# Transposing x1 for the feed-forward by DMA from SBUF to SBUF instead of on TensorE

## The diff under test

TensorE's transposes of x1, their PSUM tiles' evictions and the semaphores of both go. SyncE's program gets `x1_turn(half)`: for each of the four tiles, once it is normalised, four transposing DMAs of 128 x 1024 elements (256 KB) go from `res` to the four buffers of `x1t[half]`. For half 0 it stands in SyncE's queue ahead of the third residual load of half 1 (`k == 10`); for half 1 ahead of the third feed-forward bias load. TensorE waits for all sixteen transfers of a half before it reads them first, in the low-rank product `ht`.

```diff
         e.wait_ge(sem["at_ld"], 16)
-        e.wait_ge(sem["tre_v"], 8)
-        e.wait_ge(sem["tre_a"], 8)
+        e.wait_ge(sem["xta_ld"], 256)
         ht(0)
...
                 if c == 0 and half == 1:
-                    e.wait_ge(sem["tre_v"], 16)
-                    e.wait_ge(sem["tre_a"], 16)
+                    e.wait_ge(sem["xtb_ld"], 256)
                     ht(1)
...
-                            if c == 0 and half == 0:
-                                x1_transpose(16 + g * 4 + t)
...
     def sync_prog(e):
+        def x1_turn(half):
+            done = sem["xta_ld" if half == 0 else "xtb_ld"]
+            for t in range(4):
+                tile = 4 * half + t
+                e.wait_ge(sem["ap_v"], tile + 1)
+                for j in range(4):
+                    dst = x1t[half][j][:, :].rearrange(
+                        "p (c f) -> p c f", c=8)[:, :, t * 128:(t + 1) * 128]
+                    e.dma_start_transpose(
+                        dst, res[tile][:, j * 1024:(j + 1) * 1024]
+                    ).then_inc(done, 16)
...
         for k in range(16):
             half, c = k // 8, k % 8
+            if k == 10:
+                e.wait_ge(sem["o_t"], NU)
+                x1_turn(0)
             if k >= 2:
                 e.wait_ge(sem["pj_v"], 4 * (k - 1))
...
         for c in range(NCH):
+            if c == 2:
+                x1_turn(1)
             if c < 2:
```

More of the change, by code:

```diff
@@ L225, in build_nc @@
     sem = {n: nc.alloc_semaphore(n) for n in (
-        "const_ld", "wk0_ld", "wk1_ld", "wv0_ld", "wv1_ld",
+        "const_ld", "xta_ld", "xtb_ld", "wk0_ld", "wk1_ld", "wv0_ld", "wv1_ld",
         "wo0_ld", "wo1_ld", "at_ld", "xn0_ld", "xn1_ld", "bi0_ld", "bi1_ld",
@@ L370, in attn_out @@
             mm.then_inc(sem["o_t"], 1)
[L372 to L388, removed]
         e.wait_ge(sem["const_ld"], 128)
@@ L447, in tensor_prog @@
                 attn_out(O_AT[G])
-            if G_PJ1 <= G < G_PJ1 + 16:
-                x1_transpose(G - G_PJ1)
         def ht(half):
@@ L588, in rstd_chain @@
                          bias=0.0, scale=-0.5).then_inc(sem["rs_a"], 1)
[L590 to L597, removed]
         for G, (kind, half, i) in enumerate(DENSE):
@@ L626, in scalar_prog @@
                     rstd_chain(half, 4 * half, 4 * half + 4)
[L627 to L630, removed]
         def square2(n):
@@ L791, in ln1 @@
                                 ).then_inc(sem["ap_v"], 1)
[L793 to L800, removed]
         for G, (kind, half, i) in enumerate(DENSE):
@@ L816, in vector_prog @@
                 ln1(half)
-            if G_PJ1 <= G < G_PJ1 + 16 and (G - G_PJ1) % 2 == 0:
-                x1t_evac(G - G_PJ1)
         def hb_evac(i):
@@ L829, in vector_prog @@
         hb_evac(1)
-        for k in range(16, 32, 2):
-            x1t_evac(k)
         def ff_evac(n):
```

## The computation

```python
x = layernorm(x + attn(x))                      # this is x1
out = einsum('bsd,od->bso', x, W) + b
h = einsum('bsd,erd->bser', x, A)               # low-rank product
contrib = einsum('bser,e,eor->bso', h, probs, B)
x = layernorm(x + out + contrib)
```

## Baseline

| | before |
|---|---|
| time, median of 3 runs | 1516.86 us (1515.42 to 1518.76) |
| profiled execution: its time, span of its slowest core | 1515.36 us, 1513.8 us |
| TensorE busy | 1460.9 us, 97% of the span |
| VectorE, ScalarE, GpSimd busy | 759.5, 277.3, 143.1 us |
| software queue (GpSimd's loads) | 130.04 MB, 52.4% of the DMA engines |
| hardware queue (SyncE's transfers) | 56.86 MB, 11.7% |
| chain that ended last | TensorE 84%, DMA 10%, VectorE 2% |
| transposes of x1 on TensorE | 256 |
| evictions of them | 16 on VectorE (0.69 us each), 16 on ScalarE (1.02 us each) |

### Its profile

The page is one execution under the profiler, slowest core; times in us unless marked ns, Lnnn a source line. Parts: engine busy times, 40 slices in busy tenths (PEclk is TensorE's granted clock), DMA queues, the critical chain, the costliest instruction groups (busy, mean ns, idle before and its releaser), DMA issues.

```text
span 1513.8 us, 20093 instructions; the slowest of 8 cores (1499.9 to 1513.8 us)
## 1 busy us (share of the span) xinstructions
PE 1460.9 (97%) x7200; PEld 667.8 (44%) x7200; DVE 759.5 (50%) x1289; ACT 277.3 (18%) x735; POOL 143.1 (9%) x255
## 2 busy tenths in 40 slices
PE   5899999999999999999999899999999999999996
PEld 2344444444444444444444444545444444444442
DVE  5777666666666676666153796752111211211144
ACT  2222000000000000000365574422000100100034
POOL 1011111111111111113000000010000000000000
PEclk9999999999999999999999999999999999999998
DMA  8886776777766767777977343882625526427359
GB/s 206 213 214 129 114 115 110 114 115 115 115 114 112 116 115 115 113 115 119 166 128 133 110 164 97 211 174 55 117 38 97 93 50 109 80 46 125 56 153 292
DMA packets 64784, 188.18 MB, mean 124 GB/s; under 512 B 6704, under 2 KB 6832, under 8 KB 64688
## 3 DMA queue, kind: packets, MB, share of 16 engines
q0 software_dynamic: 42416, 130.04, 52.4%
q1 hardware_dynamic: 22272, 56.86, 11.7%
HBM read 300.12 MB, written 16.78 MB: 209 GB/s over the span
## 4 chain that ended last, share of the span: by engine, by line
PE 84%; DMA 10%; DVE 2%; issue 1%; SPq 1%; ACT 1%; POOL 0%; ACTq 0%; DVEq 0%; POOLq 0%
PE psB L313 19%; PE psA L313 18%; PE psB L478 15%; PE psA L478 15%; PE psA L437 6%; DMA xs<-xT 4%; DMA wvb<-wv 3%; PE psA L406 2%; PE psA L417 2%; PE psA L427 2%; PE psB L458 2%; PE psB L284 2%; DMA wraw<-cw 2%; DMA bias_a<-projb 1%; SPq L951 1%
## 5 line engine op out<-in xcount | busy, mean ns | idle before, releaser
L478 PE MATMUL psA<-wfs,x1ta 128*128 128x512 bf16 x1024 | 228.2, 379 | 0.0
L478 PE MATMUL psB<-wfs,x1tb 128*128 128x512 bf16 x1024 | 226.2, 379 | 0.0
L677 DVE TENSOR_TENSOR w<-wraw 128x512 f32<-128x512 bf16 x176 | 121.4, 690 | 188.4 <-DMA wraw<-cw 186.5
L313 PE MATMUL psA<-xt,wraw 128*128 128x512 bf16 x704 | 213.0, 379 | 2.0 <-DVE wab L681 2.0
L313 PE MATMUL psB<-xt,wraw 128*128 128x512 bf16 x704 | 211.3, 379 | 0.0
L313 PE MATMUL psB<-xt,wab 128*128 128x512 bf16 x704 | 209.4, 379 | 0.0
L313 PE MATMUL psA<-xt,wab 128*128 128x512 bf16 x704 | 209.4, 379 | 0.0
L892 POOL DMA_DIRECT2D wraw<-cw x192 | 102.0, 531 | 607.3 <-PE psA L313 260.0
L478 PEld LDWEIGHTS psB<-wfs,x1tb 128*128 128x128 bf16 x1024 | 100.2, 98 | 120.9
L478 PEld LDWEIGHTS psA<-wfs,x1ta 128*128 128x128 bf16 x1024 | 99.6, 98 | 117.2
L680 DVE TENSOR_TENSOR wab<-w,wraw 128x512 bf16<-128x512 f32 x176 | 121.8, 692 | 19.3 <-DVE w L677 1.4
(11 more groups left out here) (105 smaller groups left out, 1091.2 us busy)
## 6 DMA issues: line engine op xcount, KB each, us to landing
wraw<-cw POOLq DMA_DIRECT2D x192, 384.0 KB, 5.7
wfs<-Wp POOLq DMA_DIRECT2D x32, 1024.0 KB, 8.9
xs<-xT SPq DMA_DIRECT2D x32, 513.0 KB, 19.2
xst<-xn SPq DMA_DIRECT2D x16, 1024.0 KB, 5.8
out<-stg SPq DMA_DIRECT2D x32, 512.0 KB, 6.7
pjw<-projw POOLq DMA_DIRECT2D x8, 1024.0 KB, 50.5
wqb<-wq POOLq DMA_DIRECT2D x4, 512.0 KB, 13.5
wkb<-wk POOLq DMA_DIRECT2D x2, 1024.0 KB, 28.0
```

Source lines behind the costliest of these rows:

```text
L313: mm = e.matmul(pbank((oc % 2) * 4 + comp), w, xt_ap(dc, comp), start=(dc == 0), stop=(dc == DC - 1))
L478: mm = e.matmul(pbank(half * 4 + t), x1t_tile(half, dc, t), wfs[n % NWS][:, i * 512:(i + 1) * 512], start=(dc == 0), stop=False)
L677: e.tensor_add(w02[:, :], raw[:, 0:n], raw[:, 2 * n:3 * n]).then_inc(sem["w02_v"], 1)
```

## Timing with the edit

The edit cost 0.77% of the run time.

The change made the kernel slower: 1529.47 us against 1517.31 us, medians of four runs each; the ratio is 1.0077 with a 95% interval of 1.0057 to 1.0097.

What follows compares the result with a forecast made beforehand. The prediction took TensorE to bound the kernel where the change acts: 1517 us, less 15 us taken off the path, plus 3 us of contention with the weight loads, gave 1505 us, range 1499 to 1620 us.

Steps and rivals of the forecast that it cites:

- The transposes cost TensorE 0.43 us a group, 13.8 us in all: First feed-forward chunk of half 0: a group of eight transposes costs TensorE about 0.43 us, 32 groups 13.8 us.
- the forecast counted 1.37 us: Low-rank product of half 1: it waits 1.37 us for the last ScalarE eviction; other evictions give nothing back.
- TensorE bounds the kernel where the change acts, so all 15 us are on the path: Where x1 is transposed, TensorE sets the time, so the change removes about 15 us from the path.
- A half takes about 23 us at a plain load's rate: SyncE's queue: 4 MB of transposing transfers per half, at a plain 1,024 KB load's 5.8 us, need about 23 us.
- Contention with the weight loads may cost 3 us: Transposing transfers: at 23 us both halves just fit; contention with the weight loads may add some 3 us.
- The way to the other side: transposes at half the rate, 46 us a half, the end at 1540 us: Slower case: at 46 us a half, projection stalls some 22 us, half 1's low-rank product 16 us; end 1540 us.
- The residual load stands behind half 0's transposes: Projection: the residual load issued at 941.27 us now queues behind them; TensorE feels it if landing after about 951 us.

## Review

### Why the prediction was wrong

The forecast was 1505 us, 12 us faster; the kernel took 1529.47 us, 12 us slower. The main cause of the measured outcome is half 1: its transposing DMAs are issued about 4 us behind 4 MB of weight loads that use the same DMA engines, one issue stands still for 22.7 us, and TensorE waits for x1. With those weight loads held until the transposes had landed, the loads of B put ahead of them and the first pass run on other weights, the first feed-forward chunk took 29.4 us instead of 47.1, the low-rank product behind it 13.8 us instead of 16.0, and the kernel took 1505.69 to 1508.67 us, 0.68% below before. With half 1 alone by DMA, the kernel was 0.93% slower than before; with half 0 alone, 0.28%. No kernel here that computes the layer with transposes by DMA was faster than before.

Point by point:

- *The transposes cost TensorE 0.43 us a group, 13.8 us in all.* Right as a count of its work: in half 1 the chunk without transposes and without waits took 29.4 us against 39.9 before, of which 6.9 us are sixteen groups at 0.43 us. Most of the other 3.6 us are waits of TensorE before the change (2.9 us, mean over the cores), of which the forecast counted 1.37 us.
- *TensorE bounds the kernel where the change acts, so all 15 us are on the path.* This step failed, for half 0 above all. With no transposition of either kind, the kernel was only 8.6 us faster than before, and the projection of half 1 still took 63.4 us; its 256 matmuls need 55.8 us at 0.218 us. TensorE ran ahead and then stopped, 8.4 us in one place, for a residual and a bias load that came in 18 us after their issue, beside the 2 MB load of A. Profiles of the unchanged kernel gave 63.5 and 65.6 us there, and 67.0 us where only half 1 had changed. So of half 0's 6.9 us, 0 to 3.6 us were to be had. In the chunk, two cores waited 7.8 and 7.9 us for a load of B behind the weights. The profile of before had a sign of the first limit: VectorE's wait of 4.51 us for a bias load in that stretch, of which TensorE, slower then, felt 0.63 us (up to 2.8 us on other cores):

```profile
971.79 0.70 DVE L752 TENSOR_TENSOR psA<-psA,xst 128x512 f32<-128x512 f32 x1 [4.51 <-DMA bias_a<-projb]
...
973.65 20.88 PE L437 MATMUL psA<-pjw,a 128*128 128x512 bf16 x96 [0.63 <-DVE res L755]
```

- *A half takes about 23 us at a plain load's rate.* Right where no large load ran beside it: 22.7 us of issues for half 0, 22.2 us for half 1 with the weights held, and the last transfer landed 1.8 to 1.9 us after the last issue had ended. An issue of 256 KB took SyncE 1.3 to 1.4 us, and meanwhile the page's measure has the DMA engines busy throughout (104.5% from 915 to 921 us); which of the two sets the rate is not shown.
- *Contention with the weight loads may cost 3 us.* The term that was mis-sized. The chunk took 47.1 us where 29.4 us was its floor, 17.7 us more, of which TensorE stood idle for 16.1 us, and the low-rank product behind it took 2.2 us more: 19.9 us in place of 3.
- *The way to the other side: transposes at half the rate, 46 us a half, the end at 1540 us.* Its number came true for half 1, 46.1 us, but by luck: the rate was as forecast except while the weights were loaded, and half 0 took 22.7 us.
- *The residual load stands behind half 0's transposes.* It did, 5 us late, and TensorE stopped for 5.2 us there. With two tiles' transposes moved behind later residual loads, that stop went away, and the projection took 64.6 us up to its last matmul instead of 68.4. So this order accounts for most of what half 0 lost in the projection, as far as single profiles tell (the unchanged kernel's cores spread from 62.4 to 69.0 us). Moving the transposes only moved the loss: they then ran beside the load of A and the first weights (13.7 and 14.8 us for four, against 11.1 us for eight alone), TensorE waited 11.4 us in the mean for the last of them, and the kernel was 1.42% slower than before.

How the weight loads hold the transposes is in the changed kernel's trace. The first two lines are the two queues from 1016 to 1034 us, while the one issue stood; the last is SyncE's queue from 1040 to 1056 us, when the weights were in (packets, MB, share of the DMA engines):

```profile
q0 software_dynamic: 749, 2.88, 96.5%
q1 hardware_dynamic: 749, 0.19, 7.9%
...
q1 hardware_dynamic: 12734, 3.16, 104.7%
```

The two queues moved packet for packet, and a transpose's packets are short, some 250 bytes, where those of the weights were some 3,850: the transposes moved 0.19 MB in 18 us beside the weights and 3.16 MB in 16 us alone. The kernel with half 1 alone by DMA shows the same, 739 packets against 737 in 18 us. The Trainium skill, page "DMA: Bandwidth & Descriptors", section "Queues, rings and completion order", states that each DMA engine takes turns between its queues a packet at a time. The trace agrees: the counts are equal, and the first transpose of half 1 landed 27.8 us after its issue, against a median of 3.3 us. Why the issue on SyncE stands meanwhile, no run here shows.

### What to carry to other kernels

A share of 97% busy on TensorE does not make each stretch TensorE's: before work is taken from it, look for waits on loads of the engines that feed it there, which come to light when it gets faster. A transfer that the critical path waits for should not run beside megabytes of prefetch that nobody needs yet, on another queue either: here the queues took turns by packets, and the one with the short packets got a fifteenth of the other's bytes. To be issued first is not by itself enough; the prefetch has to be held until the transfer is through, and four transposes whose issues began before the weight loads were still caught by them. Here transposes by DMA fitted only where the DMA engines had nothing else to move between the tile's birth and its first use, and an urgent load behind them in the same queue paid for them.

### What the runs showed of the hardware that was not expected

- One issue of a transposing DMA stood for 18.5 to 23.9 us on every core in the kernels that had the weight loads ahead of half 1's transposes, and for no more than 3.2 us on any core where they were held. While it stands, every load behind it in SyncE's program waits too. The two queues then moved one packet each in turn: 749 packets and 749, of 2.88 and 0.19 MB.
- Waits of 9 to 12 us also cost clock. In the changed kernel the granted clock was 0.62 and 0.67 of full speed (a mix of the 1.2 and 2.4 GHz levels) in the two stretches in which TensorE stood idle, and 0.57 and 0.63 in the first 4 us after each; then 1.00. Eight matmuls that take 1.89 us took 3.15 us there, and the low-rank product of half 1 took 16.0 us instead of 13.8. These rows are of the changed kernel (stretch, its length, busy time and count of TensorE, its weight loads, VectorE, ScalarE and GpSimd, then granted clock, DMA share, GB/s):

```profile
1028.90:1038.10 9.20, 0.01 (x1) 0.04 (x2) 0.00 (x0) 0.00 (x0) 0.00 (x0) 0.62 1.06 194
1038.10:1042.00 3.90, 3.90 (x11) 1.45 (x12) 1.40 (x3) 0.72 (x2) 0.00 (x0) 0.57 1.21 221
1048.00:1058.80 10.80, 0.00 (x0) 0.00 (x0) 0.48 (x2) 0.72 (x2) 0.00 (x0) 0.67 0.95 178
1058.80:1063.00 4.20, 4.16 (x13) 1.65 (x14) 0.00 (x0) 0.00 (x0) 0.00 (x0) 0.63 0.01 4
1063.00:1067.00 4.00, 4.00 (x20) 1.79 (x19) 0.00 (x0) 0.00 (x0) 0.00 (x0) 1.00 0.00 0
```

- A transposing DMA of eight 128x128 blocks cost SyncE 1.3 to 1.4 us and landed after 3.3 us; on TensorE the eight blocks cost 0.43 us.
